# Stacking q and k together: six copies of 1024-byte packets, rows 12 partitions apart, and copies on ScalarE

## The chip, the cores and the metric

One Trainium2 chip, the kernel on its 8 cores. The batch of 32 sequences is split, four to a core; the cores don't talk to each other and run one program. The metric is the device time of the slowest core, in microseconds (us).

## What is computed

`x` is (32, 256, 128) in float32. Two blocks with post-normalisation, cut here to what matters:

```
x = layernorm(x + gated_slot_attention(x))       # 8 heads, 64 slots, two scans over 256 steps
nx = layernorm(x) * w + b                        # sequence length 256, causal
q, k, v = split(nx @ Wqkv + bqkv)                # 16 heads of 8
a = softmax(mask(q k^T / sqrt(8))) v
x2 = x + a @ Wo + bo
y = x2 + mixture_of_experts(layernorm(x2))       # 8 experts, top 2, width 512, gelu
out = layernorm(x + y)
```

## The kernel before

The four sequences of a core are called images 0 to 3 here. Each goes through three parts: A (the gated attention, in chunks of 64 steps), B (the causal attention and the gates of the experts), M (the experts). The five engines each get their own in-order list of steps, all cut from one written order, `SCHEDULE`; a token such as `B1.pqk` or `M0.up2` means a step of a part, the image, and a unit of that step. Each engine has a function for the steps in which it takes part and skips the others. Engines wait for each other by semaphores. So what stands behind a waiting instruction on its engine waits too. In `SCHEDULE` the parts of different images are interleaved: A3 and M0 run while B1 is worked on, for instance. The places that matter here read (each line a stretch of the order):

```
A1.ov1 A2.gp A1.og B0.pqk A2.y0 A2.y1 A2.pt1 A2.dv A2.yt0
M0.up0 M0.up1 A3.y0 A3.y1 A3.pt1 B1.pqk A3.dv A3.yt0 A3.yt1 B0.gate M0.up2 A3.kty0 A3.kty1 A3.kty2 M0.up3 M0.up4 A3.ht0
M0.down4 B1.tr0 M0.down5 B1.tr1 B2.pqk B1.at M0.down6 M0.down7 B1.pr2 M0.down8
M1.up8 M1.up9 B2.mt B3.pqk M1.up10 M0.end0 M1.up11 M1.up12 M1.up13 M1.up14 M1.up15
```

The scores q k^T need more than bfloat16 gives, so q and k are each split into three bfloat16 parts: part 0 is the cast, part 1 the cast of what is left, part 2 again. Six products of parts (the pairs in `PAIRS`) make the score. The six pairs are stacked along the contraction: partitions 8 x row to 8 x row + 7 of `Qst` hold q part p of the 8 columns of a head, those of `Kst` k part r, so that one matmul over 96 partitions (48 of them zero) gives a head's scores. The way there is step `pqk`:

- TensorE projects q, k and v into PSUM. VectorE adds the biases (L1089, L1090), makes the parts by three casts (L1095, L1098, L1101) and two subtractions (L1097, L1100) and then v (L1105).
- SyncE issues twelve copies from SBUF to SBUF (L479 for q, L481 for k), as each part gets ready. A copy takes 128 partitions of 256 numbers, 512 bytes each, to 8 partitions of 16 heads.
- TensorE's first score step of the image, `sc0`, waits for all of them (`s_q_stack`, `s_k_stack`).
- ScalarE has no part in `pqk`.

Then `sc` (scores by query rows, VectorE takes the maxima at L1117), `mt` (the maxima, negated and transposed, go to partitions 96 to 98 of `Qst`), `s` (scores again, now with the maximum subtracted in the matmul, ScalarE's Exp at L1320 into `pT`), `av` (times v), `tr`, `at`, `pr2`, `nh2`, `lg`, `gate`, `gt`. In part A the steps that the prediction speaks of are `dv` (ScalarE's Exp at L1270, then GpSimd's products at L1442), `yt` (ScalarE's copies at L1276), `kty` (VectorE at L973 to L977), `ht` (TensorE's transpositions at L618) and `ok` (the scores of part A). In part M, unit u of `up` is two float32 matmuls of TensorE (four records in the trace) into one of two banks and two Gelus on ScalarE (L1362); TensorE's unit u waits for the Gelus of unit u - 2. In `down`, TensorE's unit u waits for VectorE's accumulation of unit u - 2 (L1206).

ScalarE evaluates functions from tables; Exp and Gelu need different ones, and a load (ACT_TABLE_LOAD) is put ahead of the first instruction that needs another table.

Buffers that must start at zero are filled by GpSimd (`fill_attn`, L1389): for image 0 early, for image 3, which has its own buffers in `arena`, in step `B3.x1c`, one memset after the other. Images 0, 1 and 2 share one set of buffers.

## Time and profile before

| | us |
|---|---|
| median of 3 runs | 385.49 (384.35 to 387.24) |
| profiled execution, its time | 384.57 |
| its span on the slowest core (core 1) | 382.8 |
| spans of the 8 cores | 378.8 to 382.8 |
| TensorE matmuls busy | 323.5 (85% of the span) |
| VectorE busy | 206.7 (54%) |
| ScalarE busy | 161.5 (42%) |
| GpSimd busy | 86.0 (22%) |

The span runs from the first to the last instruction of a core; the time has the launch in it too. Busy time is a mean over stretches with different limits, and matmuls are pipelined, so a busy TensorE is not one at its peak. PE is TensorE's matmuls, PEld its weight loads, DVE is VectorE, ACT ScalarE, POOL GpSimd, SP SyncE. L12 is line 12 of the kernel. In rows of a timeline, like instructions that follow each other are merged (x4), with the idle time of the engine before them and what ended it in square brackets.

### The profile page before, as it was taken

What the parts mean: (1) busy time and instruction counts of PE and PEld (TensorE: products, weight loads), DVE (VectorE), ACT (ScalarE), POOL (GpSimd) and SP (SyncE); (2) the same over time, 40 slices, a digit from 0 to 9 for tenths busy, and PEclk for the clock granted to TensorE, in tenths of its full rate; (3) what the DMA queues carried; (4) which work ended last, traced back from release to release, by engine and by line L of the source; (5) the groups of instructions that cost most, each with busy time, mean ns of one, the idle gap of its engine ahead of it and who ended that gap; (6) DMA issues with size and microseconds to landing.
All of it is one profiled execution on the core that took longest, in us unless ns stands there. A gap on an engine that the chain in (4) does not pass through costs nothing.

```text
span 382.8 us, 6913 instructions; the slowest of 8 cores (378.8 to 382.8 us)
## 1 busy us (share of the span) xinstructions
PE 323.5 (85%) x2812; PEld 252.0 (66%) x2812; DVE 206.7 (54%) x565; ACT 161.5 (42%) x288; POOL 86.0 (22%) x128
## 2 busy tenths in 40 slices
PE   5759886589687899669889998769999999999894
PEld 4327755455573666338568877548788878896694
DVE  1433795264577732458786357877529525443033
ACT  1793021164011135458565640235750588508700
POOL 2949032445022031332020310520000100000000
PEclk9988996585868658969999999969999999999999
DMA  7100000000439200001500004300540000000000
GB/s 200 40 0 3 1 3 2 14 16 0 51 46 356 80 3 16 0 0 22 62 2 2 4 3 49 34 0 1 52 52 0 4 2 0 16 2 14 0 2 14
DMA packets 11099, 11.18 MB, mean 29 GB/s; under 512 B 892, under 2 KB 10300, under 8 KB 10812
## 3 DMA queue, kind: packets, MB, share of 16 engines
q1 hardware_dynamic: 11068, 10.74, 14.1%
q8 instruction: 22, 0.36, 0.4%
q14 instruction: 9, 0.07, 0.1%
HBM read 6.97 MB, written 0.52 MB: 20 GB/s over the span
## 4 chain that ended last, share of the span: by engine, by line
PE 63%; DVE 22%; ACT 8%; issue 3%; POOL 2%; DMA 1%; POOLq 0%; DVEq 0%; SPq 0%; ACTq 0%
PE ps L511 58%; ACT hx L1362 3%; POOL arena L1457 2%; DVE nmax_attn L1117 1%; DVE arena L995 1%; PE ps L591 1%; DVE arena L994 1%; PE ps L793 1%; DVE arena L990 1%; DMA k_proj<-in_k_proj 1%; DVE arena L983 1%; DVE arena L976 1%; ACT L1257 1%; PE ps L639 1%; DVE at_attn L909 1%
## 5 line engine op out<-in xcount | busy, mean ns | idle before, releaser
L511 PE MATMUL ps<-arena 64*64 64x64 f32 (+11 forms) x890 | 58.7, 265 | 7.5 <-DVE arena L930 3.8
L1362 ACT ACTIVATE hx<-ps,fc1bs 128x256 f32<-128x256 f32 x128 | 53.4, 473 | 22.8 <-PE ps L511 21.9
L511 PE MATMUL ps<-fc2s,hx 128*128 128x128 f32 x512 | 61.5, 275 | 1.7 <-DVE acc L1206 1.6
L511 PEld LDWEIGHTS ps<-fc2s,hx 128*128 128x128 f32 x512 | 59.6, 192 | 2.3 <-issue 2.0
L511 PEld LDWEIGHTS ps<-arena 64*64 64x64 f32 (+5 forms) x890 | 42.8, 153 | 17.6 <-issue 9.6
L1206 DVE SCALAR_TENSOR_TENSOR acc<-ps,gatesm,acc 128x128 f32<-128x128 f32 x64 | 22.2, 349 | 35.0 <-PE ps L511 34.8
L511 PE MATMUL ps<-k_masks 128*128 128x256 bf16 (+1 forms) x96 | 33.2, 346 | 0.0
L511 PE MATMUL ps<-nx2T_attn,fc1s 128*128 128x256 f32 x128 | 32.0, 390 | 0.4 <-ACT hx L1362 0.3
L1320 ACT ACTIVATE pT_attn<-ps 128x512 f32<-128x512 f32 x36 | 20.7, 598 | 26.9 <-PE ps L511 26.8
L1117 DVE TENSOR_REDUCE nmax_attn<-ps 128x2 f32<-128x512 f32 (+1 forms) x36 | 23.6, 687 | 6.7 <-PE ps L511 6.5
L511 PEld LDWEIGHTS ps<-nx2T_attn,fc1s 128*128 128x128 f32 x128 | 23.4, 195 | 4.3 <-ACT hx L1362 1.4
L511 PE MATMUL ps<-Kst_attn,Qst_attn 96*128 96x128 bf16 (+1 forms) x96 | 16.4, 284 | 5.3 <-DVE nmax_attn L1117 4.9
L1485 POOL TENSOR_TENSOR rstdm<-mvm,eps 128x2 f32<-128x2 f32 x4 | 0.8, 194 | 79.2 <-DVE mvm L1219 79.2
L511 PE MATMUL ps<-nx2T_odd,fc1s 128*128 128x256 f32 x64 | 17.4, 410 | 1.1 <-ACT hx L1362 0.9
L1282 ACT ACTIVATE arena<-arena 128x512 f32<-128x512 f32 x6 | 3.8, 632 | 32.1 <-DVE arena L995 32.1
L511 PEld LDWEIGHTS ps<-Kst_attn,Qst_attn 96*128 96x128 bf16 x96 | 8.1, 108 | 13.3 <-DVE nmax_attn L1117 9.0
L511 PE MATMUL ps<-arena,fc1s 128*128 128x256 f32 x64 | 16.0, 392 | 0.9 <-DVE acc L1206 0.4
L1423 POOL TENSOR_TENSOR arena<-arena,k_gates 128x512 f32<-128x512 f32 x12 | 12.5, 1060 | 15.2 <-DVE arena L919 11.0
L1450 POOL TENSOR_TENSOR arena<-arena 128x512 f32<-128x512 f32 x6 | 7.6, 1266 | 35.8 <-ACT arena L1282 35.8
L511 PE MATMUL ps<-Qst_attn,Kst_attn 99*128 99x256 bf16 (+1 forms) x96 | 15.5, 272 | 0.1
L511 PEld LDWEIGHTS ps<-nx2T_odd,fc1s 128*128 128x128 f32 x64 | 12.1, 206 | 4.2 <-ACT hx L1362 2.5
L511 PEld LDWEIGHTS ps<-arena,fc1s 128*128 128x128 f32 x64 | 10.9, 189 | 5.4 <-ACT hx L1362 2.8
(332 smaller groups left out, 553.1 us busy)
## 6 DMA issues: line engine op xcount, KB each, us to landing
fc1s<-in_fc SPq DMA_DIRECT2D x1, 2048.0 KB, 7.4
fc2s<-in_fc SPq DMA_DIRECT2D x1, 2048.0 KB, 12.7
Qst_attn<-parts_attn SPq DMA_DIRECT2D x18, 64.0 KB
Kst_attn<-parts_attn SPq DMA_DIRECT2D x18, 64.0 KB
arena<-arena SPq DMA_DIRECT2D x12, 64.0 KB
k_gates<-in_k_gates SPq DMA_DIRECT2D x1, 517.0 KB, 5.7
out_dram<-xo SPq DMA_DIRECT2D x4, 128.0 KB, 1.8
arena<-in_x_T SPq DMA_DIRECT2D x3, 128.0 KB, 2.1
```

The costliest lines, as they stand in the source:

```text
L511: return nc.tensor.matmul(o, l, r, start=start, stop=stop, skip_group_check=onto)
L591: last = nc.tensor.transpose(tiles(L.bank[1 + t], hp), tiles(L.Y[:, t, :], hp), ident[:])
L639: last = nc.tensor.transpose(tiles(L.bank[t], hp), tiles(L.thf[:, t, :], hp), ident[:])
L793: last = nc.tensor.transpose(tiles(S.bank[2], g), S.oT2[:, g, t * 128:(t + 1) * 128], ident[:])
L909: last = V.tensor_scalar(o[:, t, :], x[:, t, :], stats[:, t, 0:1], root[:, t:t + 1], ALU.subtract, ALU.mult)
L1117: V.tensor_reduce(o, S.bank[u % 2].rearrange("p (h n) -> p h n", h=n), AX_X, ALU.max).then_inc(S.s_s_max, 1)
L1206: V.scalar_tensor_tensor(acc[:, t, :], bank[6 + (u + 1) % 2][:, 0:128], gatesm[:, t, e:e + 1], acc[:, t, :], ALU.mult, ALU.add).then_inc(s ...
L1320: X.activation(S.pT[:, g % 2, w, :], S.bank[u % 2], ACT.Exp).then_inc(S.s_p_ready, 1)
L1362: last = X.activation(hx[:, e, f, :], bank[6 + (u + 1) % 2][:, k * N:(k + 1) * N], ACT.Gelu, bias=fc1bs[:, e * FC + f:e * FC + f + 1])
L1423: P.tensor_tensor(L.qbd[:, g], L.qk2[:, 0, t * 128:(t + 1) * 128].unsqueeze(1).broadcast_to([128, 4, 128]), headmask[:, 4 * g:4 * g + 4].u ...
L1450: P.tensor_tensor(L.thf[:, t, :], L.okE[:, t, :], L.E[:, t, :], ALU.mult).then_inc(L.s_qe_ready, 1)
L1457: P.tensor_tensor(L.rstdg[:], L.rstdg[:], neghalf[:], ALU.pow).then_inc(s_ms_root, 1)
```

## The change

- The pairs are put in another order, and `Qst` and `Kst` become one buffer `QK` with q and k of a head side by side. Row i of a pair goes to partitions i, i + 12, ..., i + 84.
- VectorE casts its parts straight into `rows`, a source buffer of six rows (q part p and k part r side by side), which lies over the first half of `pT`. Parts 1 and 2 of q and k go to two separate pieces of it. Each part is used by more than one row; the repeats are copied by ScalarE, three activations of 512 columns in a new step `pqk`, which stands in ScalarE's order where `B*.pqk` stands in `SCHEDULE`. The order itself is the same.
- SyncE issues six copies, 128 packets of 1024 bytes each. Rows 1 to 3 also wait for ScalarE's copies.
- VectorE's wait for the last `av` of the image before comes ahead of the first cast, since `rows` lies in `pT`.
- GpSimd's fill has one memset of 96 partitions and 4096 words for two of 2048, and the ones are written in strided pieces.

```diff
-PAIRS = [(p, r) for p in range(PARTS) for r in range(PARTS - p)]
+PAIRS = [(0, 0), (1, 0), (0, 1), (1, 1), (2, 0), (0, 2)]
...
-            S.Qst = buf("Qst", [128, NH, N], BF16)
-            S.Kst = buf("Kst", [128, NH, N], BF16)
+            S.QK = buf("QK", [128, NH, 2, N], BF16)
             S.pT = buf("pT", [128, 2, 3, 512])
+            S.rows = S.pT[:, 0].rearrange("p w n -> p (w n)").bitcast(BF16).rearrange("p (r j n) -> p r j n", r=len(PAIRS), j=2)
...
-            S.parts = buf("parts", [128, PARTS, 2, N], BF16)
...
-                for part in range(PARTS):
-                    sp.wait_ge(S.s_parts_ready, nth(attn_turn[b], PARTS, part + 1))
-                    for row, (p, r) in enumerate(PAIRS):
-                        at = slice(row * HD, (row + 1) * HD)
-                        if p == part:
-                            sp.dma_start(S.Qst[at], S.parts[:, part, 0, :]).then_inc(S.s_q_stack, 16)
-                        if r == part:
-                            sp.dma_start(S.Kst[at], S.parts[:, part, 1, :]).then_inc(S.s_k_stack, 16)
+                for row, (p, r) in enumerate(PAIRS):
+                    sp.wait_ge(S.s_parts_ready, nth(attn_turn[b], PARTS, max(p, r) + 1))
+                    if 0 < row < 4:
+                        sp.wait_ge(S.s_dup_ready, nth(attn_turn[b], 3, row))
+                    sp.dma_start(S.QK[row:KMAX:KMAX // HD].rearrange("p h j n -> p h (j n)"),
+                                 S.rows[:, row].rearrange("p j n -> p (j n)")).then_inc(S.s_stack, 16)
...
                 if attn_before[b] is not None:
-                    dve.wait_ge(S.s_q_stack, STACKED * attn_turn[b])
-                    dve.wait_ge(S.s_k_stack, STACKED * attn_turn[b])
-                V.tensor_copy(S.parts[:, 0], S.qkf[:]).then_inc(S.s_parts_ready, 1)
-                dve.wait_ge(S.s_parts_ready, nth(attn_turn[b], PARTS, 1))
-                own(V.tensor_tensor(S.qkf[:], S.qkf[:], S.parts[:, 0], ALU.subtract))
...
+                    dve.wait_ge(S.s_o2_ps, nth(attn_turn[b] - 1, G4, G4))
...
+                part = [S.rows[:, 0]] + [S.rows[:, k:k + 2].rearrange("p r j n -> p (r j) n")[:, 0:4:3, :] for k in (1, 4)]
+                V.tensor_copy(part[0], S.qkf[:]).then_inc(S.s_parts_ready, 1)
+                for p in (1, 2):
+                    dve.wait_ge(S.s_parts_ready, nth(attn_turn[b], PARTS, p))
+                    own(V.tensor_tensor(S.qkf[:], S.qkf[:], part[p - 1], ALU.subtract))
+                    V.tensor_copy(part[p], S.qkf[:]).then_inc(S.s_parts_ready, 1)
                 dve.wait_ge(s_pv_ps, nth(b))
-                if attn_before[b] is not None:
-                    dve.wait_ge(S.s_o2_ps, nth(attn_turn[b] - 1, G4, G4))
...
+            def pqk(b):
...
+                S = attn[b]
+                act.wait_ge(S.s_parts_ready, nth(attn_turn[b], PARTS, 1))
+                for j, row in ((1, 1), (0, 2)):
+                    X.activation(S.rows[:, row:row + 4:3, j, :], S.rows[:, 0:1, j, :].broadcast_to([128, 2, N]), ACT.Copy)\
+                        .then_inc(S.s_dup_ready, 1)
+                act.wait_ge(S.s_parts_ready, nth(attn_turn[b], PARTS, 2))
+                X.activation(S.rows[:, 3], S.rows[:, 1:3].rearrange("p r j n -> p (r j) n")[:, 0:4:3, :], ACT.Copy)\
+                    .then_inc(S.s_dup_ready, 1)
...
-                words = [x.rearrange("p h n -> p (h n)").bitcast(F32) for x in (S.Qst, S.Kst)]
-                fills = [(kept[b].gates, 0.0), (S.mparts, 0.0), (words[0][0:KMAX], 0.0), (words[1][0:KMAX], 0.0), (words[1][KMAX:128], ONES2),
+                words = S.QK.rearrange("p h j n -> p (h j n)").bitcast(F32)
+                fills = [(kept[b].gates, 0.0), (S.mparts, 0.0), (words[0:KMAX], 0.0),
+                         (words[KMAX:128].rearrange("p (h j n) -> p h j n", h=NH, j=2)[:, :, 1, :], ONES2),
                          (S.vaug, 0.0), (S.vaug[:, :, :, HD:HD + 1], 1.0)]
```

## Rows read from the trace of the kernel before

**Rows 1.** Page, part 4: shares of the chain that ended last, by engine.

```profile
PE 63%; DVE 22%; ACT 8%; issue 3%; POOL 2%; DMA 1%; POOLq 0%; DVEq 0%; SPq 0%; ACTq 0%
```

**Rows 2.** Timeline (start us, duration us, engine, line, operation): image 1's last issue.

```profile
185.28 0.61 SPq L479 DMA_DIRECT2D Qst_attn<-parts_attn  x1
```

**Rows 3.** Stretches: length, busy PE, PEld, DVE, ACT, POOL, PEclk, DMA share, GB/s.

```profile
191.50:191.75 0.25, 0.25 (x3) 0.22 (x2) 0.22 (x2) 0.12 (x1) 0.06 (x1) 1.00 0.01 0
...
284.00:284.50 0.50, 0.50 (x7) 0.43 (x6) 0.00 (x0) 0.50 (x2) 0.00 (x0) 1.00 0.00 0
```

**Rows 4.** Timeline of all engines: the first scores of images 1 and 3.

```profile
192.88 0.40 PE L511 MATMUL ps<-Kst_attn,Qst_attn 96*128 96x128 bf16 x4
...
284.50 0.39 PE L511 MATMUL ps<-arena 96*128 96x128 bf16 x4
```

**Rows 5.** Waits between 176 and 194 us: who waited for what, total, times, longest.

```profile
PEld ps L511 <- DMA Qst_attn<-parts_attn: 0.3, 1, 0.3
```

**Rows 6.** Timeline: ScalarE's next step after image 0's split.

```profile
104.34 0.18 ACT L1270 ACTIVATE arena<-ps 128x16 f32<-128x16 f32 x1 [8.79 <-PE ps L511]
```

**Rows 7.** Timeline of image 1: its casts, ScalarE, GpSimd, VectorE's and TensorE's A3 steps.

```profile
176.58 1.28 ACT L1270 ACT_TABLE_LOAD   x1
...
177.50 0.43 DVE L1095 CAST parts_attn<-qkf_attn 128x512 bf16<-128x512 f32 x1
...
178.69 0.43 DVE L1098 CAST parts_attn<-qkf_attn 128x512 bf16<-128x512 f32 x1
...
178.71 0.18 ACT L1270 ACTIVATE arena<-ps 128x16 f32<-128x16 f32 x1 [0.85 <-PE ps L511]
...
178.97 2.86 POOL L1442 TENSOR_TENSOR arena<-k_gsa,arena 128x128 f32<-128x128 f32 x6 [12.76 <-ACT arena L1270]
...
179.21 1.09 ACT L1276 ACTIVATE arena<-ps 128x512 f32<-128x512 f32 x2 [0.31 <-PE ps L591]
...
183.04 0.42 DVE L973 TENSOR_TENSOR arena<-ps,arena 128x256 f32<-128x256 f32 x1
...
183.82 0.27 PE L618 MATMUL ps<-k_gates,arena 128*128 128x128 f32 x1
...
186.62 4.24 PE L511 MATMUL ps<-arena 64*64 64x64 f32 x70 [0.87 <-DVE arena L983]
```

**Rows 8.** Timeline: the Copy of mT between two rounds of Gelus.

```profile
208.57 0.38 ACT L1311 ACTIVATE mT_attn<-ps 48x256 bf16<-48x256 f32 x1 [1.14 <-PE ps L748]
```

**Rows 9.** Timeline of image 2: B1's aT, the second cast, pr2, down8.

```profile
230.30 0.39 ACT L1335 ACTIVATE aT_attn<-ps 128x256 f32<-128x256 f32 x1 [3.62 <-PE ps L801]
...
231.74 0.43 DVE L1098 CAST parts_attn<-qkf_attn 128x512 bf16<-128x512 f32 x1
...
231.89 0.61 PE L511 MATMUL ps<-k_attn,aT_attn 128*128 128x128 f32 x4
...
234.09 6.85 PE L511 MATMUL ps<-fc2s,hx 128*128 128x128 f32 x56 [1.59 <-DVE acc L1206]
```

**Rows 10.** Timeline of image 3: the Gelus of M1.up10 and up11, the second cast.

```profile
268.40 1.71 ACT L1362 ACTIVATE hx<-ps,fc1bs 128x256 f32<-128x256 f32 x4 [1.34 <-PE ps L511]
...
269.26 0.43 DVE L1098 CAST arena<-arena 128x512 bf16<-128x512 f32 x1
```

**Rows 11.** Timelines of GpSimd and VectorE: the late fill and a CAST beside it.

```profile
244.24 7.54 POOL L1389 MEMSET arena<- 128x256 f32 x7
...
245.05 1.76 DVE L1168 CAST topf_attn<-topi_attn 128x16 f32<-128x16 uint32 x1
```

**Rows 12.** Line L1389: memsets by tile, duration ns min/median/max, first and last start.

```profile
L1389 POOL MEMSET Qst_attn<- x1: 1802/1802/1802, 27.0 to 27.0; 96x2048 f32 x1
```

**Rows 13.** Stretches, columns as in rows 3: before image 2's later scores.

```profile
252.00:252.50 0.50, 0.00 (x0) 0.00 (x0) 0.44 (x3) 0.00 (x0) 0.00 (x0) 0.50 0.00 0
```

**Rows 14.** Cores: span and mean granted clock of TensorE.

```profile
core 1: 382.8 us, clock 0.896
...
core 6: 378.8 us, clock 0.904
```

More of the change, by code:

```diff
@@ L285, in attn_lane @@
             S.bank = [ps[:, k, :] for k in range(first_bank, first_bank + 3)]
-            S.s_q_stack = sem(f"q_stack{n}")
-            S.s_k_stack = sem(f"k_stack{n}")
+            S.s_stack = sem(f"stack{n}")
+            S.s_dup_ready = sem(f"dup_ready{n}")
             S.s_mx_stack = sem(f"mx_stack{n}")
@@ L486, in mt @@
                 sp.wait_ge(s_mt_ready, nth(b))
-                sp.dma_start(S.Qst[KMAX:KMAX + PARTS], S.mT[:]).then_inc(S.s_mx_stack, 16)
+                sp.dma_start(S.QK[KMAX:KMAX + PARTS, :, 0, :], S.mT[:]).then_inc(S.s_mx_stack, 16)
             def end1(m):
@@ L725, in sc @@
                         pe.wait_ge(s_r1_ready, nth(1))
-                    pe.wait_ge(S.s_q_stack, STACKED * (attn_turn[b] + 1))
-                    pe.wait_ge(S.s_k_stack, STACKED * (attn_turn[b] + 1))
+                    pe.wait_ge(S.s_stack, STACKED * (attn_turn[b] + 1))
                     pe.wait_ge(s_vaug_ready, nth(b))
@@ L733, in sc @@
                     for j in range(4):
-                        mm(tiles(o, j), S.Qst[0:KMAX, 4 * u + j, 0:128], S.Kst[0:KMAX, 4 * u + j, 0:128], j == 0, False)
+                        mm(tiles(o, j), S.QK[0:KMAX, 4 * u + j, 0, 0:128], S.QK[0:KMAX, 4 * u + j, 1, 0:128], j == 0, False)
                     last = mm(o, identb[:], negmask[:], False, True)
@@ L737, in sc @@
                     for j in range(2):
-                        mm(o[:, j * N:(j + 1) * N], S.Qst[0:KMAX, 2 * (u - 4) + j, 128:N], S.Kst[0:KMAX, 2 * (u - 4) + j, :],
+                        mm(o[:, j * N:(j + 1) * N], S.QK[0:KMAX, 2 * (u - 4) + j, 0, 128:N], S.QK[0:KMAX, 2 * (u - 4) + j, 1, :],
                            j == 0, False)
@@ L763, in scores @@
                     n = N if w < 2 else 128
-                    mm(o[:, j * n:(j + 1) * n], S.Kst[0:KMAX + PARTS, h, w // 2 * 128:w // 2 * 128 + 128], S.Qst[0:KMAX + PARTS, h, N - n:N], j == 0, False)
+                    mm(o[:, j * n:(j + 1) * n], S.QK[0:KMAX + PARTS, h, 1, w // 2 * 128:w // 2 * 128 + 128], S.QK[0:KMAX + PARTS, h, 0, N - n:N], j == 0, False)
                 if w < 2:
@@ L1092, in pqk @@
                 if attn_before[b] is not None:
-                    dve.wait_ge(S.s_q_stack, STACKED * attn_turn[b])
-                    dve.wait_ge(S.s_k_stack, STACKED * attn_turn[b])
-                V.tensor_copy(S.parts[:, 0], S.qkf[:]).then_inc(S.s_parts_ready, 1)
-                dve.wait_ge(S.s_parts_ready, nth(attn_turn[b], PARTS, 1))
-                own(V.tensor_tensor(S.qkf[:], S.qkf[:], S.parts[:, 0], ALU.subtract))
-                V.tensor_copy(S.parts[:, 1], S.qkf[:]).then_inc(S.s_parts_ready, 1)
-                dve.wait_ge(S.s_parts_ready, nth(attn_turn[b], PARTS, 2))
-                own(V.tensor_tensor(S.qkf[:], S.qkf[:], S.parts[:, 1], ALU.subtract))
-                V.tensor_copy(S.parts[:, 2], S.qkf[:]).then_inc(S.s_parts_ready, 1)
+                    dve.wait_ge(S.s_o2_ps, nth(attn_turn[b] - 1, G4, G4))
[5 more added lines that the diff above has]
+                    V.tensor_copy(part[p], S.qkf[:]).then_inc(S.s_parts_ready, 1)
                 dve.wait_ge(s_pv_ps, nth(b))
-                if attn_before[b] is not None:
-                    dve.wait_ge(S.s_o2_ps, nth(attn_turn[b] - 1, G4, G4))
                 V.tensor_tensor(S.vaug[:, :, :, 0:HD], v_bank[b][:, 0:N].rearrange("p (t h v) -> p t h v", t=T, h=NH),
@@ L1368, in _ @@
                 ("A", "softmax"): softmax, ("A", "qet"): qet, ("A", "ot"): ot,
-                ("B", "nht"): nht, ("B", "mt"): mt, ("B", "s"): exps, ("B", "av"): av, ("B", "at"): at_, ("B", "nh2"): nh2,
+                ("B", "nht"): nht, ("B", "pqk"): pqk, ("B", "mt"): mt, ("B", "s"): exps, ("B", "av"): av, ("B", "at"): at_, ("B", "nh2"): nh2,
                 ("B", "lg"): lgs, ("M", "up"): up})
@@ L1496 @@
 N_GSA_FILLED = 5
-N_ATTN_FILLED = 7
+N_ATTN_FILLED = 6
 PACKS = {
```

## The prediction

> **What bounds the kernel now.** I read the chain that ended last first: 63% of the span on it is TensorE, 22% VectorE, 8% ScalarE, and transfers are 1% [rows 1]. So a cheaper stacking transfer pays only where TensorE's first scores of an image (step `sc0`) are what waits for it. I looked at that in three views. SyncE's queue shows when the last of an image's 12 issues leaves: image 1's starts at 185.28 us and takes 0.61 [rows 2]. The stretches with the DMA share show when the transfers are over: for image 1 the share is 0.01 from 191.50 us on, for image 3 it is 0.00 from 284.00 us on [rows 3]. TensorE's timeline shows the first scores at 192.88 us and about 284.4 us (the merged row reads 284.50) [rows 4]. So the data lie ready 1.3 us ahead in image 1 and about 0.4 us ahead in image 3; images 0 and 2 have more than a microsecond as well. The view of waits does put 0.3 us of TensorE's weight loading down to the stacking DMA, once [rows 5], but the DMA engines were already silent by then and the matmuls ahead of it still ran, so I count it as nothing. What bounds the places that the change touches is the in-order queue of ScalarE, between TensorE and VectorE.
>
> **The change, part by part.**
>
> *Transfers.* Twelve issues become six: 6 x 0.61 = 3.7 us less of SyncE's queue per image [rows 2], and the same bytes in half the packets. What it earns on the path is bounded by 0.3 us from above [rows 5] and 0 from below; I take 0, since the landing was not the last wait in any of the four images [rows 3, 4]. So the sum does not need the new transfer time, only that it is not much longer. If the rate stayed as it was, image 1's 13.6 us (from the first cast's end at 177.93 [rows 7] to 191.5 [rows 3]) would end where it ends now, as the first of its issues still follows the first cast at once.
>
> *Free edits.* TensorE reads the same partitions and columns through another stride. VectorE's wait for the previous image's last `av` moves ahead of the first cast; `tr1` of that image, which needs `av3`, stands before it in VectorE's order, so it is met. SyncE's waits for the copies hold up only that image's later rows, and behind them `mt` and `end1`, which come later anyway. In image 0 ScalarE idles 8.79 us before its next step at 104.34 [rows 6], and three copies (under 2 us) fit in. That is nothing as long as that idle time stays.
>
> *Three copies per image on ScalarE, as a step `pqk` in its order.* Nearest rows for their size: two 512-column copies from PSUM take 1.09 us together, 0.55 each [rows 7], and one of 512 from SBUF will not exceed 0.63 by much; I take 0.6. The first two run while VectorE makes the second parts (casts 1.19 us apart [rows 7]); the third cannot start until the second cast ends. Whatever stands behind it on ScalarE waits for that.
>
> Image 1: the second cast ends at 178.69 + 0.43 = 179.12 us, so the third copy ends near 179.8. Behind it stand A3.dv, yt0, yt1 and then the Gelus of M0.up2. The table load for dv's Exp now runs ahead of time, from 176.58 us, while ScalarE waits for TensorE [rows 7]; with a step in front that uses the Gelu table it can only start after the third copy: 179.8 + 1.28 = 181.08 us instead of 178.71, 2.4 us late. From there two ways lead to A3's scores. GpSimd's products take 2.86 us after dv [rows 7], so they end at 184.2 instead of 181.83, and VectorE's L973, which ran at 183.04 because it had the gate of image 0 to do until then, starts at 184.25: 1.2 us late. On TensorE, up4 waits for the Gelus of up2, which start at 181.08 + 0.18 + 1.09 + 1.28 = 183.65 instead of 181.58, and the first `ht` transposition (183.82) stands behind up4, so it comes at about 183.65 + 0.86 (two Gelus, half of a round in rows 10) + 1.1 (up4, twice the 0.61 of half as many columns in rows 9) = 185.6: 1.8 us late. A3.ok0 (186.62 [rows 7]) needs the first two states. I take 1.4, between 1.2 and 1.8, nearer to VectorE's, because it does the states one after the other. I see nothing that catches this up: A3's scores, softmax and transposes are the next pieces of the chain that ended last.
>
> Image 2: the third copy ends at 231.74 + 0.43 + 0.05 + 0.6 = 232.8 us; behind it stands the copy of B1's aT, now at 230.30, then at 232.8 to 233.2. TensorE's `pr2` (231.89, 0.61 us) moves to 233.2 to 233.8. After it TensorE idles until 234.09 for VectorE's accumulation, 1.59 us [rows 9], so the cost is 0 with 0.25 us to spare. If that cover is gone (casts slower by 0.33 each, see below) it costs up to 0.4.
>
> Image 3: the second cast ends at 269.26 + 0.43 = 269.69, the third copy at about 270.35. Behind it stand the Gelus of M1.up10 and up11, now from 268.40 us [rows 10]. TensorE can't run ahead: up12 waits for up10's Gelus and has only two banks. Start 1.95 us late, and the round of Gelus and matmuls closes on itself, so all of the 1.95 us is on the path; TensorE stands idle for it.
>
> Does a Copy under the Gelu table make ScalarE load another table? mT's Copy at 208.57 follows Gelus after 1.14 us of waiting for TensorE alone, no load between [rows 8]. So no.
>
> *VectorE's casts* now write two separated pieces of 256 columns. They take 0.43 us for 512 columns, and the subtraction between them, of the same size, at most the 0.76 that the 1.19 leave [rows 7]. If separated pieces cost a cast that, each of two gets 0.33 slower. Bounds 0 and +1.1 us over images 1 to 3 (0.33, 0.4, 0.33); I take 0, the pieces being long.
>
> *The late fill on GpSimd (for image 3, at 244.24 us).* Two memsets of 2048 words become one of 4096. This is not free beside VectorE: its CAST of 16 columns at 245.05 took 1.76 us, ending with the third memset [rows 11]. One 2048-word memset takes 1.80 [rows 12]; it began at 246.81 - 1.80 = 245.0, so one of 4096 would, by twice that, end at 245.0 + 3.6 = 248.6, and the CAST and image 3's normalised rows come 1.7 us later. But ScalarE's table load and VectorE's next blocked steps were waiting for the following memsets too, and the total of the fill stays 7.5 us, so the gate of image 1 and the first maximum of image 2's scores end 0.1 to 0.5 us later; I take 0.15.
>
> **Sum.** 1.4 + 0 + 1.95 + 0.15 = 3.5 us. The profiled execution took 384.57 us (span 382.8), the three runs had a median of 385.49, 0.9 above it; the same steps are in each, so I add the sum to the median: 389.0 us, 0.9% slower. Against no change a measurement of this kernel can tell about 1%, so this stands just inside it.
>
> **The rivals.** (a) Image 1's stall is hidden: VectorE's slack or GpSimd's is larger than I found, and only image 3 pays: 385.49 + 2.1 = 387.6. For it: 2.4 us of delay already shrink to 1.2 on one of the two ways. Against: the other way. (b) Not slower: the clock pays back. The granted clock is at half (0.50, 1.2 GHz) where TensorE had stood idle before image 2's scores [rows 13], and the eight cores, which run one program, differ by 4.0 us in span, core 6 at 0.904 and core 1 at 0.896 [rows 14]. The fill moves idle time from after image 2's first scores to before them. If the slowest core came out at the clock of the quickest, 4.0 us return: 385.0. It decides once no core stays near 0.896; against it, all eight would have to. (c) Dearer: the casts lose their speed (+1.1) and the 1.95 us of idle in image 3 brings half clock into work that TensorE bounds: work that takes 1.5 us at full clock takes 3. 385.49 + 3.5 + 1.1 + 1.5 = 391.6. For it: half clock has followed idle time before [rows 13]; against: the casts' pieces of 256 columns are long. (d) Copy makes ScalarE load a table and load back, 2 x 1.28 in images 1 and 3 each: 394. Rows 8 speak against it. The Trainium skill (ScalarE: Activation LUTs, section "Table sets: the hidden batching unit") says that cheap functions, copy among them, stand in every set; the trace agrees, with no load ahead of the Copy at 208.57 us. (e) The change doesn't do what it says: the scattered rows land later, not sooner. At half as long again, 13.6 + 6.8 us, image 1's scores would wait 6.8 - 1.3 - 1.4 = 4.1 us and image 3's 6.8 - 0.4 - 1.95 = 4.4, together 385.49 + 3.5 + 8.5 = 397.5; it decides from about 2.4 us of delay on. Against it: the bytes are the same and the packets half as many. The Trainium skill (SBUF — State Buffer, section "Door 1: The DMA port swizzle") ties a transfer's rate to the number of SBUF ports that its partitions reach; by its map eight neighbouring partitions reach two ports and eight that lie 12 apart reach eight. By that rule the transfer gets shorter, an estimated 3.4 us at four times the rate, and the sum stays what it is; no row of the kernel before shows scattered rows.
>
> **How the numbers follow.** Forecast 0.55, at 389.0, from 388 to 390. (a) 0.12, (b) 0.10, (c) 0.16, (d) 0.02, (e) 0.05. The range takes in the forecast, (a), (c) and the upper half of (b): 385.3 to 392.0. Slower by over 1% is above 389.3: not quite half of the forecast, (c), (d) and (e), 0.44. Faster by over 1% (below 381.6) needs (b) and more: 0.03. The rest, 0.53, is within 1%.
>
> **What would show it.** Right: ScalarE's third copy ending 0.6 us after the second cast in each image; in image 1 the Exp load after it and A3.ok0 1.2 to 1.8 us later against the first cast than now; in image 3 the Gelus of up10 starting 1.9 us later, with TensorE idle before up12; image 2's `down8` still released by VectorE; DMA silence at least 0.4 us ahead of every `sc0`. Wrong: a table load ahead of a copy, `sc0` released by a DMA, casts of 0.7 us, or a mean clock of the slowest core outside 0.89 to 0.905, which would move the total by more than the stalls.

## The result and the profile after

The changed kernel takes 390.45 us (median of 4 runs, 388.75 to 391.35) against 386.15 us for the kernel before (median of 4). The ratio is 1.0108, with a 95% interval of 1.0065 to 1.0151: slower by 1.1%. The profiled execution took 388.75 us, with spans of 381.5 to 386.8 us on its eight cores. All rows of it below are of core 6, the slowest, unless another is named; [rows 1 to 13] are of core 1 of the kernel before. The ratios leave out executions in which one half of the chip's cores ran over 1% longer than the other; the traces of two experiments (TensorE kept busy, and the fill moved without copies) are of such executions, whose halves differ almost only ahead of image 1's first cast, and are read behind it.

The page, first the queue of the transfers (packets, MB, share of 16 engines' span), then the shares of the chain that ended last:

```profile
q1 hardware_dynamic: 7804, 10.74, 9.3%
...
PE 62%; DVE 22%; ACT 8%; issue 2%; POOL 2%; DMA 2%; SPq 0%; POOLq 0%; DVEq 0%; ACTq 0%
```

The share of the queue was 14.1% with 11068 packets before. The chain's shares are those of [rows 1] to within a point: nothing new bounds the kernel.

Stretches after image 1's and image 3's split, columns as in [rows 3]:

```profile
185.00:185.50 0.50, 0.50 (x3) 0.45 (x4) 0.40 (x2) 0.50 (x2) 0.00 (x0) 1.00 0.06 18
...
185.50:186.00 0.50, 0.50 (x5) 0.40 (x4) 0.47 (x2) 0.09 (x1) 0.00 (x0) 1.00 0.00 0
...
276.50:277.00 0.50, 0.50 (x4) 0.45 (x3) 0.00 (x0) 0.37 (x1) 0.00 (x0) 1.00 0.19 55
...
277.00:277.50 0.50, 0.50 (x5) 0.34 (x4) 0.00 (x0) 0.47 (x3) 0.00 (x0) 1.00 0.00 0
```

Image 1's data are silent from 185.50 us on, image 3's from 277.00. Packet by packet, the last of an image's rows lands 7.0 us after the end of its first cast (images 0 to 2, mean of the cores), where it was 13.6 to 13.8 us. So the transfer became half as long, and bought nothing, as the first scores wait for other work.

Image 1 on the timeline, to be held against [rows 7] and the first row of [rows 4]:

```profile
178.34 1.15 ACT L1305 ACTIVATE pT_attn<-pT_attn 128x512 bf16<-128x512 bf16 x2 [1.41 <-DVE pT_attn L1093]
...
179.53 0.63 ACT L1308 ACTIVATE pT_attn<-pT_attn 128x512 bf16<-128x512 bf16 x1
...
180.18 1.28 ACT L1264 ACT_TABLE_LOAD   x1
...
181.48 0.18 ACT L1264 ACTIVATE arena<-ps 128x16 f32<-128x16 f32 x1
...
181.74 2.23 POOL L1449 TENSOR_TENSOR arena<-k_gsa,arena 128x128 f32<-128x128 f32 x6 [15.15 <-ACT arena L1264]
...
184.00 0.42 DVE L969 TENSOR_TENSOR arena<-ps,arena 128x256 f32<-128x256 f32 x1 [0.37 <-POOL arena L1449]
...
185.81 0.27 PE L615 MATMUL ps<-k_gates,arena 128*128 128x128 f32 x1
...
186.78 0.38 PE L615 MATMUL ps<-k_gates,arena 128*128 128x128 f32 x2
...
187.09 1.29 DVE L979 TENSOR_TENSOR arena<-ps,k_gsa 128x512 f32<-128x512 f32 x2 [0.17 <-PE ps L615]
...
187.84 4.24 PE L508 MATMUL ps<-arena 64*64 64x64 f32 x70 [0.68 <-DVE arena L979]
...
194.01 0.39 PE L508 MATMUL ps<-QK_attn 96*128 96x128 bf16 x4
```

The first cast starts 0.38 us later than in the kernel before for reasons that lie ahead of it (177.88 against 177.50), so that much is taken off each shift. ScalarE's third copy ends at 180.16; the table load for the Exp, which before ran from 176.58 us while ScalarE waited, now starts after it and Exp starts 2.39 us late (181.48 - 0.38 - 178.71). GpSimd's products behind it take 2.23 us where they took 2.86, so VectorE's L969 (L973 before) is 0.58 late only. A3's scores (187.84 against 186.62) come 0.84 us late, released by the second of three VectorE instructions (L979, L983 before), and that one had waited 0.17 us for TensorE's second transposition (L615, the `ht` step of the second state). In the kernel before the three ran without a wait:

```profile
185.02 0.73 PE L618 MATMUL ps<-k_gates,arena 128*128 128x128 f32 x2
...
185.29 1.88 DVE L983 TENSOR_TENSOR arena<-ps,k_gsa 128x512 f32<-128x512 f32 x3
```

The second transposition was over at 185.29 us there and the second L983 started at 185.89, so it had 0.6 us to spare. It ends at 187.06 in the changed kernel, 1.38 us late.

Image 0's next step on ScalarE still waits for TensorE, for 6.07 us instead of the 8.79 of [rows 6], so its copies cost nothing there.

Image 2, against [rows 9]:

```profile
233.96 0.37 ACT L1341 ACTIVATE aT_attn<-ps 128x256 f32<-128x256 f32 x1
...
234.38 0.71 PE L508 MATMUL ps<-k_attn,aT_attn 128*128 128x128 f32 x4 [1.11 <-ACT aT_attn L1341]
...
235.31 0.91 PE L508 MATMUL ps<-fc2s,hx 128*128 128x128 f32 x6 [0.23 <-DVE acc L1200]
```

aT's copy waits for the third copy, `pr2` for aT, and `down8` is still released by VectorE: 1.22 us later than before, exactly as much as the first cast of this image (231.77 against 230.55). Cost 0.

The late fill, against [rows 11]:

```profile
245.46 7.39 POOL L1395 MEMSET arena<- 128x256 f32 x6
...
246.27 3.47 DVE L1162 CAST topf_attn<-topi_attn 128x16 f32<-128x16 uint32 x1
```

VectorE's CAST of 16 columns stands for 3.47 us until the merged memset ends. Image 3's normalised rows wait with it, and image 2's `sc2`, which waits for VectorE's maxima, starts at 254.59 us in place of 253.18: 0.19 us late, once the 1.22 of this stage are taken off.

Image 3, ScalarE and TensorE, against [rows 10]:

```profile
269.45 1.15 ACT L1305 ACTIVATE arena<-arena 128x512 bf16<-128x512 bf16 x2 [1.48 <-DVE arena L1093]
...
270.64 0.63 ACT L1308 ACTIVATE arena<-arena 128x512 bf16<-128x512 bf16 x1
...
271.18 1.55 ACT L1368 ACTIVATE hx<-ps,fc1bs 128x256 f32<-128x256 f32 x4
...
272.05 5.41 PE L508 MATMUL ps<-nx2T_odd,fc1s 128*128 128x256 f32 x16 [1.91 <-ACT hx L1368]
```

The second cast ends 0.92 us later than before (270.61 against 269.69), the Gelus of M1.up10 start 2.78 later (271.18 against 268.40): 1.86 us of waiting, which TensorE shows as 1.91 us idle ahead of up12. But the sixteen matmul records after it take 5.41 us. The stretches say why (the third number from the end is PEclk):

```profile
272.00:274.00 2.00, 1.95 (x6) 1.64 (x7) 0.83 (x6) 1.11 (x4) 0.90 (x2) 0.66 0.50 141
...
274.00:276.00 2.00, 2.00 (x7) 1.55 (x6) 0.60 (x2) 1.13 (x4) 0.00 (x0) 0.50 0.57 175
```

The granted clock is 0.66 and 0.50 there, so for some 3.4 us TensorE ran at 1.2 GHz. On core 3 of the same execution the clock stayed at 1.00 after the same idle time, and the same sixteen records took 4.05 us. Its timeline and its stretches:

```profile
270.52 4.05 PE L508 MATMUL ps<-nx2T_odd,fc1s 128*128 128x256 f32 x16 [1.91 <-ACT hx L1368]
```

```profile
270.00:272.00 2.00, 1.48 (x7) 1.33 (x8) 1.29 (x7) 1.51 (x5) 0.45 (x2) 1.00 0.47 141
...
272.00:274.00 2.00, 1.93 (x10) 1.29 (x9) 0.60 (x2) 1.62 (x5) 0.44 (x1) 1.00 0.50 153
```

Seven of the eight cores fell to half clock in this place for 3.4 us, core 3 did not; in the kernel before no core was at half clock between 262 us and 377 us (the spans end a few us later).

**The shift stage by stage.** VectorE executes the same 565 instructions in both kernels, so on each core the start of an instruction can be set against its start in the kernel before, both counted from VectorE's first instruction. From image 1's first cast to A3's first masked scores the changed kernel needs 0.83 to 0.84 us more on each of the eight cores. From image 1's search for its two experts to its gates, beside the fill, 0.17 to 0.19 more. From image 3's third cast into M1's `down` steps, 3.19 to 3.53 more on the seven cores with half clock, 1.84 on core 3. Everywhere else behind image 1's cast the mean over the cores differs by less than 0.1 us (single cores by up to 0.9, around image 2's scores, where half clock falls differently). The sum of the means is 0.83 + 0.18 + 3.11 = 4.1 us; the medians differ by 4.3. Ahead of image 1's first cast a core can shift by -5.1 to +4.3 us between the two executions, with a mean of -0.6: that stretch has half clock in every kernel, 44 to 82 us of it over all the traces kept here, and the more a core has, the later its first cast (a correlation of 0.97), so the spans scatter with it.

### The profile page after: what moved, and what is told of

Its sections match the earlier page's. It is cut to its first block, busy times and chain, and to the rows that moved or that the text cites. A ratio compares the mean times of both kernels' runs of the same rounds, so it can differ in the third digit from the quotient of the medians.

```text
span 386.8 us, 6908 instructions; the slowest of 8 cores (381.5 to 386.8 us)
## 1 busy us (share of the span) xinstructions
PE 327.2 (85%) x2812; PEld 255.1 (66%) x2812; DVE 207.2 (54%) x565; ACT 167.9 (43%) x300; POOL 85.3 (22%) x126
## 3 DMA queue, kind: packets, MB, share of 16 engines
q1 hardware_dynamic: 7804, 10.74, 9.3%
## 4 chain that ended last, share of the span: by engine, by line
PE 62%; DVE 22%; ACT 8%; issue 2%; POOL 2%; DMA 2%; SPq 0%; POOLq 0%; DVEq 0%; ACTq 0%
PE ps L508 57%; ACT hx L1368 3%; DMA hx<-in_x_T 2%; POOL arena L1464 2%; DVE nmax_attn L1111 1%; PE ps L588 1%; DVE arena L991 1%; DVE arena L990 1%; PE ps L789 1%; DVE arena L986 1%; DVE topf_attn L1162 1%; DVE qkf_attn L1096 1%; ACT L1368 1%; ACT L1251 1%; PE ps L636 1%
## 5 line engine op out<-in xcount | busy, mean ns | idle before, releaser
L508 PE MATMUL ps<-QK_attn 96*128 96x128 bf16 (+3 forms) x192 | 31.7, 277 | 2.9 <-DVE nmax_attn L1111 2.5
L508 PEld LDWEIGHTS ps<-QK_attn 96*128 96x128 bf16 (+1 forms) x192 | 16.2, 106 | 15.0 <-DVE nmax_attn L1111 6.9
L508 PE MATMUL ps<-nx2T_odd,fc1s 128*128 128x256 f32 x64 | 21.1, 481 | 2.9 <-ACT hx L1368 2.8
L508 PEld LDWEIGHTS ps<-nx2T_odd,fc1s 128*128 128x128 f32 x64 | 14.6, 241 | 6.4 <-ACT hx L1368 3.8
L1368 ACT ACT_TABLE_LOAD x6 | 7.7, 1283 | 14.0 <-PE ps L508 13.9
```

What stands on the lines that cost most here:

```text
L508: return nc.tensor.matmul(o, l, r, start=start, stop=stop, skip_group_check=onto)
L1368: last = X.activation(hx[:, e, f, :], bank[6 + (u + 1) % 2][:, k * N:(k + 1) * N], ACT.Gelu, bias=fc1bs[:, e * FC + f:e * FC + f + 1])
```

## Experiments

The theory: the loss is what stands behind ScalarE's copies in ScalarE's order, plus half clock that follows TensorE's idle time in image 3; the transfers neither cost nor earn. Rivals: the scattered transfers or the smaller number of issues cost or shift something; the clock differed by chance. The table gives the shifts against the kernel before, as means over the eight cores of one profiled execution, the number of cores with half clock after image 3's split, the queue's share of the page, the landing of image 1's last row after the first cast's end, and the ratio (or the time, where there was one run).

| kernel | image 1 | fill | image 3 | half clock | queue | landing | ratio |
|---|---|---|---|---|---|---|---|
| before | 0 | 0 | 0 | 0 | 14.1% | 13.6 us | 1 |
| changed | 0.83 | 0.18 | 3.11 | 7 | 9.3% | 7.0 | 1.0108 (1.0065 to 1.0151) |
| before, with copies | 0.82 | 0.00 | 3.23 | 8 | 14.2% | 13.6 | 1.0055 (1.0018 to 1.0093) |
| copies later | 0.00 | 0.18 | 0.00 | 0 | 9.3% | 12.7 | 1.0004 (0.9980 to 1.0027) |
| no copies | 0.00 | 0.18 | 0.00 | 0 | 9.4% | 7.2 | 0.9966 (0.9933 to 0.9999) |
| adjacent partitions | 0.84 | 0.18 | 3.43 | 8 | 13.9% | 13.7 | 388.28 us |
| before, scattered | 0.00 | 0.00 | 0.00 | 0 | 9.2% | 9.3 | 387.18 us |
| third copy later | 0.83 | 0.18 | 1.17 | 0 | 9.5% | 7.0 | 386.48 us |
| TensorE kept busy | 0.84 | 0.18 | 2.79 | 0 | 9.3% | 7.0 | 1.0080 (1.0030 to 1.0130) |

The three times without a ratio are single runs, and runs of the kernel before lie up to 4 us apart, so these times decide nothing; the shifts do.

**The copies alone, in the kernel before.** What they write is read by nothing.

```diff
+            def pqk(b):
+                ...
+                for j, row in ((1, 1), (0, 2)):
+                    X.activation(S.rows[:, row:row + 4:3, j, :], S.parts[:, 0:1, j, :].broadcast_to([128, 2, N]), ACT.Copy)
+                act.wait_ge(S.s_parts_ready, nth(attn_turn[b], PARTS, 2))
+                X.activation(S.rows[:, 3], S.parts[:, 1], ACT.Copy)
```

> The kernel before with the three copies of the changed kernel added at pqk in ScalarE's order, written to a place that nothing reads; the twelve transfers and the fill as before. Theory: image 1 loses 0.8 us and image 3 3.1 us (1.9 of waiting, the rest half clock), so 389.5 to 390.5 us, a ratio of 1.008 to 1.012. Rival (the transfers or the fill cause the loss): 386 to 387, ratio 1.000 to 1.003. Second rival (the clock of the changed kernel's runs differed by chance): a loss of 2.7 us, with no half clock after image 3's split.

Timeline of this kernel, ScalarE in image 1 and TensorE in image 3:

```profile
178.38 0.63 ACT L1315 ACTIVATE pT_attn<-parts_attn 128x512 bf16<-128x512 bf16 x1
...
179.02 1.28 ACT L1271 ACT_TABLE_LOAD   x1
...
270.31 5.46 PE L512 MATMUL ps<-nx2T_odd,fc1s 128*128 128x256 f32 x16 [1.91 <-ACT hx L1374]
```

The copies push the table load behind them again, and TensorE is idle for the same 1.91 us and then runs sixteen records in 5.46. With the twelve old transfers and the old fill, image 1 loses 0.82 us and image 3 3.23: the stalls of the changed kernel are reproduced whole, and half clock with them (3.4 us on each of the eight cores). The ratio, 1.0055, came out below the 1.008 to 1.012 expected, and below the 1.0105 that these 4.05 us make; in the profiled execution the stretch ahead of image 1 was 2.1 us shorter in the mean. Whether that is chance is left open; the stage shifts do not depend on it.

**The copies at other places of ScalarE's order, all else as changed.**

```diff
-B0.gate M0.up2 A3.kty0 A3.kty1 A3.kty2 M0.up3 M0.up4 A3.ht0
+B0.gate M0.up2 A3.kty0 A3.kty1 A3.kty2 M0.up3 B1.dup0 B1.dup1 M0.up4 A3.ht0
-M1.up14 M1.up15 M0.end1 B2.s0 B2.s1 M1.b2 M1.down0 M1.down1 B2.s2 M1.down2
+M1.up14 M1.up15 M0.end1 B2.s0 B2.s1 B3.dup0 M1.b2 M1.down0 M1.down1 B2.s2 B3.dup1 M1.down2
```

(`dup0` is the first two copies, `dup1` the third; images 0 and 2 keep their place.)

> The changed kernel with ScalarE's copies at other places of ScalarE's order alone: image 1's three behind the Gelus of M0.up3, image 3's first two behind the Exp of B2.s1 and its third behind that of B2.s2. Theory (the steps behind the copies on ScalarE wait, and TensorE's clock falls after image 3's wait): the 0.8 us of image 1 and the 3.1 us of image 3 go, the fill's 0.2 stays, so 386 to 387 us, a ratio to the kernel before of 1.000 to 1.003, no half clock after image 3's split; the data land later than in the changed kernel but still ahead of sc0 (last issue about 2.4 us before the landing). Rival (the copies cost wherever they stand, or the wait comes from the transfers): 389 to 391 us as in the changed kernel, ratio 1.007 to 1.012.

Timeline of its slowest core (3): image 1's third copy and first scores, then the same two of image 3:

```profile
185.36 0.63 ACT L1308 ACTIVATE pT_attn<-pT_attn 128x512 bf16<-128x512 bf16 x1
...
193.23 0.39 PE L508 MATMUL ps<-QK_attn 96*128 96x128 bf16 x4
...
278.06 0.64 ACT L1308 ACTIVATE arena<-arena 128x512 bf16<-128x512 bf16 x1
...
284.53 0.39 PE L508 MATMUL ps<-arena 96*128 96x128 bf16 x4
```

Stretches in which the transfers of the two images fall silent:

```profile
191.00:191.50 0.50, 0.50 (x5) 0.28 (x3) 0.50 (x2) 0.09 (x1) 0.00 (x0) 1.00 0.00 0
...
283.50:284.00 0.50, 0.50 (x14) 0.28 (x7) 0.00 (x0) 0.30 (x1) 0.00 (x0) 1.00 0.05 14
```

Both shifts are 0.00 on all eight cores, and none falls to half clock. Image 1's data land 5.7 us later than in the changed kernel and still about 2 us ahead of its scores, image 3's 7.6 us later and about 1 us ahead. So the same copies, transfers and fill cost nothing but the fill's 0.18 us where no one waits behind them. The loss was the place.

**No copies at all.** The parts lie as q0 q1 q2 k0 k1 k2, and each DMA takes its pair as two pieces of 512 bytes (in one of the six pairs, q2 and k0, they lie side by side and go as one of 1024).

```diff
+                    sp.dma_start(S.QK[row:KMAX:KMAX // HD],
+                                 S.parts[:, p:PARTS + r + 1:PARTS + r - p]).then_inc(S.s_stack, 16)
-                    sp.dma_start(S.QK[row:KMAX:KMAX // HD].rearrange("p h j n -> p h (j n)"),
-                                 S.rows[:, row].rearrange("p j n -> p (j n)")).then_inc(S.s_stack, 16)
...
-                ("B", "nht"): nht, ("B", "pqk"): pqk, ("B", "mt"): mt,
+                ("B", "nht"): nht, ("B", "mt"): mt,
```

> The changed kernel without any copy on ScalarE: the parts lie as q0 q1 q2 k0 k1 k2, and each of the six DMAs takes its two pieces of 512 bytes from where they lie, to the same scattered partitions. Theory: time as before, 386 to 387 us (ratio 1.000 to 1.003), since only the fill's 0.2 us is left of the cost. On the landing it tells issues from packets: if the six issues set it, it comes about 7 us after the first cast as in the changed kernel; if the number of packets sets it, about 13.7 us as in the kernel before. Rival (scattered rows cost the time themselves): 389 to 391 us.

Its page, the queue's row:

```profile
q1 hardware_dynamic: 10364, 10.74, 9.4%
```

10364 packets instead of 7804, and the same share of the engines, the same landing. So packets of 1024 bytes were not needed for the short transfer, and the copies that made them were not either. The ratio, 0.9966, is a little below what was expected; the stages show the fill's 0.18 us and nothing else behind image 1's cast, and a start shorter by 1.6 us in the mean of the profiled execution, so what the 1.3 us are stays open.

**Packet size without the spread.** Row i goes to partitions 8i to 8i + 7.

```diff
-                    sp.dma_start(S.QK[row:KMAX:KMAX // HD].rearrange("p h j n -> p h (j n)"),
+                    sp.dma_start(S.QK[row * HD:(row + 1) * HD].rearrange("p h j n -> p h (j n)"),
```

> The changed kernel with row i on partitions 8i to 8i+7, as in the kernel before, in place of rows 12 apart; packets of 1024 bytes and six issues stay. Theory: the time is that of the changed kernel (388.5 to 391.5 us), whatever the landing does, as long as it is not 5 us later. Landing: if six issues and the packets' number set it, 7 us after the first cast as in the changed kernel; if the spread over partitions made it short, more, up to 13.7 us.

```profile
q1 hardware_dynamic: 7804, 10.74, 13.9%
```

7804 packets, six issues, and 13.9% and 13.7 us again: all that the change won in the transfer is gone. The stage shifts stay the changed kernel's; the one run, 388.28 us, came out just under the 388.5 expected.

**The spread without anything else.** Twelve transfers of 512-byte packets as before, to partitions 12 apart.

```diff
-                        at = slice(row * HD, (row + 1) * HD)
+                        at = slice(row, KMAX, KMAX // HD)
```

> The kernel before with its twelve transfers of 512-byte packets, but each to 8 partitions that lie 12 apart; no copies, fill as before. Theory: the time is that of the kernel before (384 to 387.5 us). Landing: the spread alone makes a transfer short, so the packets (66 to 80 ns each in the kernel before, 32 ns where six scattered transfers took pieces of 512 bytes) fall to about 32 ns, and the last landing is set by the twelve issues, 12 x 0.65 + 2.4 = about 10 us after the first cast. Rival (the number of issues and of semaphores sets it): 13.7 us as before.

```profile
q1 hardware_dynamic: 11068, 10.74, 9.2%
```

9.2%, and a landing 9.3 us after the cast: the twelve issues take 7.9 us, and the last row lands 1.3 us after them. The four kernels make a square: a packet takes 71 to 75 ns (512 bytes) or 137 to 142 ns (1024) where eight neighbouring partitions are written, and 30 to 33 or 52 to 55 ns where they lie 12 apart. The spread does it, by 2.4 to 2.6 times; packet size and number of issues do next to nothing to the share. The Trainium skill (SBUF — State Buffer, section "Door 1: The DMA port swizzle") ties the rate to the ports that the partitions reach, two for eight neighbours and eight for these; the trace agrees with the direction, with 2.6 times at most, where an estimate from the number of ports alone, eight to two, would be four times.

**Half the copies' wait: image 3's third copy alone moved.**

```diff
-B3.pqk M1.up10 M0.end0 M1.up11
+B3.pqk B3.dup0 M1.up10 M0.end0 M1.up11 B3.dup1
```

> The changed kernel with image 3's third copy alone moved, behind the Gelus of M1.up11; all else stays. It asks how much idle time of TensorE the fall of the clock takes in this place. Theory: the Gelus of up10 wait 1.3 us in place of 1.9 (they follow the first two copies), and those of up12 another 0.3 (0.63 less the 0.36 that ScalarE has to spare in a round), so image 3 loses 1.3 to 1.6 us where the clock stays full, and 2.6 to 2.9 where it falls; image 1 loses 0.84 as in the changed kernel. Rival (the loss of image 3 is the copies' own time, 1.8 us, and half clock that comes whatever the wait): 3.1 us as before.

TensorE's wait for the Gelus of up10, and the sixteen records after it:

```profile
271.06 4.05 PE L508 MATMUL ps<-nx2T_odd,fc1s 128*128 128x256 f32 x16 [1.24 <-ACT hx L1368]
```

Idle for 1.24 us instead of 1.91, and the clock stays full on all eight cores; image 3 loses 1.17 us, just under what was expected at full clock. Taking 0.67 us of waiting away saves 1.94.

**The wait left, the idle time filled.** Fourteen matmuls on TensorE between up11 and up12, into a bank that nothing reads then.

```diff
-M1.up10 M0.end0 M1.up11 M1.up12 M1.up13
+M1.up10 M0.end0 M1.up11 W0.k0 M1.up12 M1.up13
+            def keep(_, n):
+                for _ in range(14):
+                    mm(attn[3].bank[2][:, 0:128], wfg, wv)
```

> The changed kernel as it is, with 14 matmuls of 128x128 on TensorE put between M1.up11 and M1.up12, into a bank that nothing reads then: they fill most of the 1.9 us in which TensorE waits for the Gelus of up10 (14 x 0.122 = 1.7). The wait itself stays. Theory (of image 3's 3.2 us, 1.9 are the wait on ScalarE and 1.3 the half clock that TensorE's idle time brings): no half clock after image 3's split, image 3 loses 1.9 us in place of 3.2 on all eight cores, and the ratio to the kernel before is 1.005 to 1.008. Rival (the 1.3 us come from something else that the wait shifts): 3.2 us and half clock as before, or more, if the added matmuls are in the way.

TensorE's timeline on its slowest core (7), the added matmuls and the sixteen records after them:

```profile
272.48 3.29 PE L508 MATMUL ps<-k_proj 128*128 128x128 f32 x28
...
275.60 3.95 PE L508 MATMUL ps<-nx2T_odd,fc1s 128*128 128x256 f32 x16
```

No core falls to half clock, and the sixteen records take 3.95 us, as they do at full clock. The size missed: a matmul in float32 is two records, so fourteen took 3.3 us and not 1.7, up12 came 2.9 us late in place of 1.84, and image 3 lost 2.79 us. That is 1.1 us more waiting and still 0.4 us less loss than on most cores of the changed kernel (3.19). The half clock follows the idle time, not the wait.

**What the shorter transfer is worth when the order asks for it.** The first two scores of image 2 moved ahead by some 8 us, on the version without copies (its merged memset made two again), and the same move on the kernel before.

```diff
-M0.down12 M0.down13 M0.down14 B1.nh2 B3.x1c M0.down15 B1.lg
-M1.up0 M1.up1 B3.nht B1.gate B2.sc0 B2.sc1 M1.up2 B2.sc2 B2.sc3 M1.up3
+M0.down12 B2.sc0 M0.down13 B2.sc1 M0.down14 B1.nh2 B3.x1c M0.down15 B1.lg
+M1.up0 M1.up1 B3.nht B2.sc2 B2.sc3 B1.gate M1.up2 M1.up3
```

> The version without ScalarE's copies, the memset in two, and image 2's first two score steps moved ahead in the written order, behind M0.down12 and M0.down13, where the data of the kernel before had not landed and those of six scattered transfers have (7 us after the first cast, about 239 us); sc2 and sc3 go ahead of the gate of image 1. Theory: VectorE's first two maxima leave the stretch in which TensorE waits 2.8 us for them, so 1 to 2 us faster than the kernel before. Rival (VectorE's accumulation of M0's last units is held up by the maxima as long): within 0.5 us of the kernel before.

VectorE's maximum of `sc0` now runs between two accumulations of M0:

```profile
240.34 0.69 DVE L1109 TENSOR_REDUCE nmax_attn<-ps 128x4 f32<-128x512 f32 x1
```

The ratio is 0.9881 (0.9804 to 0.9958); from image 2's first cast to image 3's the kernel needs 3.8 us less, more than the 1 to 2 us expected. The expectation counted VectorE's waits alone. Each core of the kernel before also has 6.8 us of half clock around image 2's scores (on core 1 the stretch of [rows 13] lies in it); with the move seven cores have none there, and the eighth 3.4 us.

> The kernel before with the move of image 2's first score steps alone (sc0 and sc1 behind M0.down12 and M0.down13, sc2 and sc3 ahead of the gate). Theory (the earlier landing is what makes this move pay): the data land 13.6 us after the first cast, some 5 us after TensorE reaches sc0 in its new place, so M0.down13 waits as long; with 1 to 3 us gained later, 2 to 4 us slower than the kernel before, a ratio of 1.004 to 1.011. Rival (the landing does not matter): 0.985 to 0.995 as with scattered rows.

TensorE at `sc0` in the kernel before with that move:

```profile
246.94 0.61 PE L511 MATMUL ps<-Kst_attn,Qst_attn 96*128 96x128 bf16 x4 [6.77 <-DMA Qst_attn<-parts_attn]
```

It waits 6.77 us for the stacking transfer, and the kernel is slower: 1.0118 (1.0046 to 1.0189), 5.6 us more between the two casts, more than expected. Against the kernel before, the move comes out 1.2% faster with the short landing (0.3% of it is there without the move) and 1.2% slower with the long one. That is the gain of the changed transfer, which the order as it was could not use.

**The late fill moved to where VectorE is not hurt.** On the version without copies, on the same with the scores' move, and on the kernel before.

```diff
-... A3.pr B1.s8 B2.x1c A3.x1
+... A3.pr B1.s8 B2.x1c A3.x1 B3.fill
...
-                if b == 3:
-                    fill_attn(3, s_late_filled)
+            def fill3(b):
+                pool.wait_ge(s_x1_ready, nth(3))
+                fill_attn(b, s_late_filled)
```

> The version without ScalarE's copies (six DMAs of two 512-byte pieces), the 4096-word memset in two again, and the whole late fill of GpSimd moved from B3.x1c to A3.x1, some 20 us earlier, where GpSimd idles 12.3 us. Theory (VectorE's CAST and its normalised rows for image 3 stand still beside the memsets, and behind them ScalarE's Exp of the gate and the first Gelus of M1): 3.5 us of waiting on VectorE between 246 and 250 us go, of which TensorE shows 1.0 + 0.9 us and a part of 2.8 us as idle, so 2 to 4 us faster than the kernel before, 382 to 384 us. Rival (the memsets then block VectorE's steps of image 2, whose rows TensorE waits for, as long): 385 to 387 us.

> The version without ScalarE's copies with both moves: the late fill at A3.x1, and image 2's sc0 and sc1 behind M0.down12 and M0.down13. Theory: the fill's move alone left TensorE 0.56 us idle ahead of image 2's later scores, so the scores' move adds at most 0.5 to 1 us to it: a ratio to the kernel before of 0.976 to 0.981, 377.5 to 379.5 us. Rival (the two gains add up, 2.1% and 1.2%): 0.965 to 0.970. Second rival (with the fill gone the maxima only hold up VectorE's accumulation): 0.980 to 0.985.

> The kernel before with nothing changed but the place of the late fill, A3.x1 in place of B3.x1c. Theory (the fill's gain has nothing to do with the stacking): the ratio of the same move on the version without copies, 0.974 to 0.985, unless image 2's scores then come ahead of the landing, 13.6 us after the first cast: the move brings them some 3 us closer to it, where 1 to 2 us were to spare, so up to 2 us of the gain may be lost, 0.980 to 0.988. Rival (it needs the quick landing to pay at all): 0.995 to 1.000.

VectorE's CAST in the kernel before with the fill moved:

```profile
246.40 0.17 DVE L1168 CAST topf_attn<-topi_attn 128x16 f32<-128x16 uint32 x1
```

It takes 0.17 us, where it took 1.76 [rows 11] and 3.47 in the changed kernel. The ratios are 0.9792 (0.9737 to 0.9847; 380.06 us) without copies, 0.9819 (0.9755 to 0.9883) with both moves, 0.9826 (0.9745 to 0.9908) on the kernel before. Between the casts of images 2 and 3 the three need 6.3 to 6.6 us less in the mean, and 0.7 us more ahead of image 2, where the memsets now meet VectorE's normalised rows. The two moves do not add up: without copies, the stages behind image 1's cast come to 5.9 us less with either the fill's move alone or both, so the fill's takes away the same wait, as the second rival had it. And its gain has nothing to do with the stacking.

It is also more than the 2 to 4 us expected. Of the 6.6 us without copies, 4.7 go between VectorE's search for image 1's experts and its gates, where the memsets stood. The other 1.8 go behind that, and there the clock plays a part: no core of the version without copies has half clock around image 2's scores now, and the same four records of `up` beside them take 1.02 us instead of 1.91 (first the kernel before, then the fill moved without copies):

```profile
254.86 1.91 PE L511 MATMUL ps<-nx2T_odd,fc1s 128*128 128x256 f32 x4
...
248.35 1.02 PE L506 MATMUL ps<-nx2T_odd,fc1s 128*128 128x256 f32 x4
```

No run parts the clock's share from that of the waits.

The Trainium skill (SBUF — State Buffer, section "Who interferes with whom") says that a cast of VectorE in a two-port mode and an operation of GpSimd contend for the same ports: whichever is issued first holds them for its whole instruction, and the other is blocked. The trace agrees: in the changed kernel the merged memset starts at 246.20 us and the CAST at 246.27, and they end at 249.71 and 249.74. No row tells in which mode the CAST ran.

The version without copies and with the fill moved beats both kernels, by 2.1% against the kernel before; the version with both moves is not measurably different.

## Why the prediction was right or wrong, point by point

- **Direction and mechanism** held: a slowdown from what stands behind the copies in ScalarE's order, 389.0 us forecast and 390.45 measured, inside the range of 385.3 to 392.0.
- **Image 1, 1.4 us (1.2 to 1.8): mis-sized.** It measured 0.84, below the lower bound. The chain was right up to dv's Exp (2.4 late forecast, 2.39 measured). Two sizes behind it failed. "GpSimd's products take 2.86 us after dv": 0.6 us of those came while VectorE subtracted and made its third cast (two of the six products took 0.85 and 0.58 us, all others about 0.41); in the changed kernel the products come after that work and take 0.41 us each, so VectorE's way was 0.58 late and not 1.2. TensorE's way was 1.6 late at the first `ht`, as forecast to 0.2, but the prediction left out that the second, on which A3.ok0 hangs too, had 0.6 us to spare: 1.38 late there, it held VectorE up by 0.24 us more. So TensorE's way ended last, and set the 0.84.
- **Image 2, 0**, with 0.25 us to spare: held (0.00; the trace shows 0.23 us of waiting for VectorE).
- **Image 3, 1.95 us: the wait right, the loss not.** 1.86 us of waiting, 1.91 of idle time, 1.84 lost on the core whose clock stayed full. The step that failed is the one that put half clock after this idle time into rival (c) and not into the sum: it came on seven cores of eight and cost 1.35 us on five of them (3.19 - 1.84) and 1.69 on two, priced at 1.5 in the rival. The runs with a shorter wait and with a filled one tie it to the idle time.
- **The fill, 0.15 us (0.1 to 0.5)**: 0.18.
- **Casts, 0 (up to +1.1)**: the casts still follow each other at 1.19 us (231.77 and 232.96 in image 2). That half of rival (c) is out.
- **Transfers, 0**: held for the time. That they get shorter was left open; they became half as long. The estimate of 3.4 us, which let the whole 13.6 us shrink four times, missed: 7.0 measured, of which the six issues alone, with their waits, take 4.5, and the packets became 2.4 to 2.6 times as quick and not four.
- **Rivals.** (a): image 1's stall was not hidden, only 0.56 us of its term was. (b): the clock did not pay back; it took. (c): its clock half came true. (d): no table load ahead of a copy; the one seen in image 1 stands behind the copies. (e): the scattered rows land 6.6 us sooner.
- **The sum**: 3.5 forecast, 4.1 by stages. The errors had opposite signs, -0.56 in image 1 and +1.2 in image 3, so that the sum came as near as it did is in part luck.

## What to carry to other kernels

A transfer that gets shorter pays only where its landing is the last wait; before judging such a change, move the consumer to where the new landing allows it, and see whether the same move fails with the old one. Work that is put on an engine off the critical path costs by its place in that engine's order, not by its length: the 1.8 us of copies here cost 4 us at one place and nothing at another. Where a wait makes a busy TensorE idle, reckon with half clock behind it, which here cost 1.35 us or more after 1.9 us of idle time on 23 cores of 24 (three kernels) and nothing after 1.2.

## What was not expected of the hardware

- Writing eight partitions that lie 12 apart instead of next to each other makes an SBUF-to-SBUF packet 2.4 to 2.6 times as quick (about 73 to 30 ns for 512 bytes, 139 to 54 for 1024), and six transfers in pieces of 512 bytes land nearly as soon as in pieces of 1024 (7.2 and 7.0 us after the cast).
- The issue of one of these DMAs, 128 packets, holds SyncE's queue for 0.61 us whether the packets have 512 bytes or 1024 (medians of both kernels); six took 4.5 us with the waits between them. The last landing comes 2.4 us after the last issue's end with six scattered transfers, 1.3 with twelve, and 5.7 (twelve) and 9.1 us (six) where neighbouring partitions are written.
- TensorE's clock fell after 1.91 us of idle time in otherwise dense work, but not on every core: seven of eight in the changed kernel, all eight in the two other kernels with that wait.
- A memset of 3.5 us on GpSimd holds up a VectorE instruction of 0.17 us for all of its length; moving one late fill of 7.5 us gave 5.6 us of the stages of the kernel before and 5.9 without copies, part of it by the clock.
